# Multi-layer kernel on Trainium2: preparation and attention in one block, waiting per bank and buffer

## The edit

Both phases share one block, so each engine goes from its last job of preparation to its first of attention with no barrier. In its place stand single waits: the first user of a PSUM bank in attention waits for the last reader in preparation; the first queries and scores wait for the keys made; the first query of pair 1 waits for the last product of weights; the first load of weights and the first write to `pT_second` wait for the stores of weights to DRAM; SyncE, ahead of its attention jobs, waits for the last of six kinds of preparation jobs; ScalarE waits for the last product. The rotation of keys has its own buffer `p_rot1`. The first body puts its queries and scores on other banks. The wait for the stores of weights ahead of the stores of values 0 and 1 goes, and all semaphores of both phases exist at once.

```diff
--- before.py
+++ after.py
@@ -64,7 +64,7 @@
     nc.vector.memset(spots.next(), 0.0)
 
 
-def attention_prepare(nc, t, ins):
+def attention_prepare(nc, t, ins, block):
 
 
 
@@ -73,15 +73,15 @@
             return ctx.enter_context(nc.sbuf_tensor(name, shape, dt))
 
         def sem(name):
-            return ctx.enter_context(nc.semaphore(name))
+            return t.sem(name)
 
         heads, wout = sb("heads", [P, H, 5 * RANK]), sb("wout", [P, H, D])
         raw_in, raw_pe = sb("raw_in", [P, 2, KC, P]), sb("raw_pe", [P, PAIRS, 2, ROPE])
         wq = sb("wq_others", [P, PAIRS - 2, 2, WQ], F32R)
+        rot1, rot2 = sb("p_rot1", [P, NC2, QC]), sb("p_rot2", [64, NC2, QC])
         w_in = sb("w_in", [P, 2, 2, KC, P], F32R)
         xb = [x.rearrange("p (t d) -> p t d", d=D) for x in t.early_x]
         xTh, xTl = sb("xTh", [P, 2, KC, N], F32R), sb("xTl", [P, 2, KC, N], F32R)
-        rot1, rot2 = t.rot1, sb("p_rot2", [64, NC2, QC])
...
...
@@ -101,7 +101,6 @@
                  "prod_ps", "prod_high", "prod_low", "rope_high", "rope_low", "turned_high", "turned_low",
                  "u_rotated", "u_turned", "u_added", "u_high", "u_low")}
 
-        block = ctx.enter_context(nc.Block())
         x_v = ins["x"].rearrange("b (t p) d -> b p t d", p=P)
 
 
@@ -258,16 +257,25 @@
                 return 4 + SHARE_PJ.index(x) % 3
             return (1, 7, 0)[SHARE_PR.index(x) % 3]
 
+        def readers(y):
+
+            return {"xT_ps": lambda: [XL(*y[1:])], "values_ps": lambda: [VO(y[1])],
+                    "proj_ps": lambda: {"k": [R1(*y[1:3])], "q": [QL(*y[1:3]), R2(*y[1:3])],
+                                        "m": [U1(y[-1])], "t": [U2(0), U2(1)]}[y[3]],
+                    "prod_ps": lambda: [PL(y[1])]}[y[0]]()
+
         def user_before(x):
 
             for share, n in ((SHARE_T, 2), (SHARE_PJ, 3), (SHARE_PR, 3)):
                 if x in share and share.index(x) >= n:
-                    y = share[share.index(x) - n]
-                    return {"xT_ps": lambda: [XL(*y[1:])], "values_ps": lambda: [VO(y[1])],
-                            "proj_ps": lambda: {"k": [R1(*y[1:3])], "q": [QL(*y[1:3]), R2(*y[1:3])],
-                                                "m": [U1(y[-1])], "t": [U2(0), U2(1)]}[y[3]],
-                            "prod_ps": lambda: [PL(y[1])]}[y[0]]()
+                    return readers(share[share.index(x) - n])
             return []
+
+        t.wq_stored, t.kq_stored = wq_stored, kq_stored
+        t.bank_free = {bank(x): [done(y) for y in readers(x)] for x in TENSOR}
+        t.keys_made = [[done(f(b, c)) for f in (KL, QL) for c in range(NC2)] for b in range(2)]
+        t.first_queries = [done(UL(a)) for a in range(2)]
+        t.last_of = {x[0]: done(x) for order in (TENSOR, VECTOR, SCALAR, POOL) for x in order}
 
         def wq_of(h):
             return t.wqs[:, h // 2] if h < 4 else wq[:, h // 2 - 2]
@@ -359,7 +367,6 @@
             sp.wait_ge(*done(RL()))
             for pair in range(2, PAIRS):
                 store_wq(pair)
-            sp.wait_ge(wq_stored, 16 * (PAIRS - 2))
             for b in (0, 1):
                 store_values(b)
 
@@ -1016,7 +1023,7 @@
                             ALU.mult).then_inc(t.xn_ready, 1)
 
 
-def attention(nc, t, ins):
+def attention(nc, t, ins, block):
 
 
 
@@ -1160,8 +1166,8 @@
                         HIGH(0, 0), EXP(1, 0, 2), EXP(1, 0, 0), OHIGH(0)]
         POOL_FIRST = [ROT(1, 1), LOW(1, 1), ROT(1, 0), LOW(1, 0), ROT(0, 1), ROT(0, 0), LOW(0, 1), LOW(0, 0), OLOW(0)]
         SYNC_FIRST = [SWAP(1, 1), SWAP(1, 0), KEEP(0), SWAP(0, 1), SWAP(0, 0), SPREAD(0)]
-        BANK_FIRST = {Q(1, 1): 6, S(0, 1, 3): 2, S(0, 1, 1): 5, S(0, 0, 1): 6, S(0, 0, 3): 4, S(0, 1, 0): 1,
-                      S(0, 0, 0): 0, Q(1, 0): 7, S(0, 0, 2): 6, S(0, 1, 2): 5, Q(0, 1): 3, Q(0, 0): 5, S(1, 1, 1): 1,
+        BANK_FIRST = {Q(1, 1): 2, S(0, 1, 3): 7, S(0, 1, 1): 5, S(0, 0, 1): 2, S(0, 0, 3): 4, S(0, 1, 0): 1,
+                      S(0, 0, 0): 0, Q(1, 0): 6, S(0, 0, 2): 7, S(0, 1, 2): 5, Q(0, 1): 3, Q(0, 0): 5, S(1, 1, 1): 1,
                       S(1, 1, 2): 3, S(1, 1, 3): 6, S(1, 0, 3): 2, S(1, 0, 1): 0, S(1, 1, 0): 2, S(1, 0, 2): 0,
                       S(1, 0, 0): 2}
         AFTER_EXPERTS = [x for x in VECTOR if x[0] == "max" and x[1] == 1][2]
@@ -1404,13 +1410,20 @@
                     load_experts(nc, t, ins, 0, slice(1, 2))
 
             job = {"spw": keep_inverses, "spr": spread_inverses, "sw": swap}
+            for kind in ("proj_ps", "u_low", "x_normal", "scale_ready", "prod_low", "rope_low"):
+                sp.wait_ge(*t.last_of[kind])
 
             for r in BODIES:
                 if 1 <= r and r + 1 < LAST:
                     queries_of_second_half(r - 1)
                     if r <= 2:
                         sp.wait_ge(wq_kept[r - 1], 16)
+                    if r == 1:
+                        sp.wait_ge(t.wq_stored, 16 * (PAIRS - 2))
                     load_wq(r + 1)
+                if r == PAIRS:
+                    for stored in t.kq_stored:
+                        sp.wait_ge(stored, 64)
                 if r in (PAIRS, 2 * PAIRS, 3 * PAIRS):
                     scores_of(r - 1)
                     queries_of_second_half(r - 1)
@@ -1439,6 +1452,10 @@
         def _(pe):
             def run(r):
                 def banks_free(x):
+                    for bank in banks_of(x, r):
+                        if USERS[bank][0] == (x, r):
+                            for reader in t.bank_free[bank]:
+                                pe.wait_ge(*reader)
                     for y, rr in bank_users(x, r):
                         if y[0] == "s":
                             pe.wait_ge(e_done, count(of("exp", y), rr))
@@ -1451,6 +1468,9 @@
 
                 def keys_here(pair):
                     b = pair // PAIRS
+                    if pair in (0, PAIRS):
+                        for made in t.keys_made[b]:
+                            pe.wait_ge(*made)
                     if b >= 2 and pair % PAIRS == 0:
                         pe.wait_ge(keys_loaded[b % 2], 96)
 
@@ -1460,6 +1480,8 @@
                     keys_here(pair)
                     if pair >= 2:
                         pe.wait_ge(wq_loaded[pair % 2], 16 * (pair // 2))
+                    elif pair == 1:
+                        pe.wait_ge(*t.last_of["prod_low"])
                     banks_free(x)
                     rhs = t.xq[:, pair // PAIRS % 2, c * QC:(c + 1) * QC]
                     for wp in range(2):
@@ -1470,7 +1492,9 @@
                     _, c, a, j = x
                     kTh, kTl = t.kTh[:, r // PAIRS % 2, :], t.kTl[:, r // PAIRS % 2, :]
                     keys_here(r)
-                    if c > 0 or r > 0:
+                    if c == 0 and r == 0:
+                        pe.wait_ge(*t.first_queries[a])
+                    else:
                         pe.wait_ge(q_split, at_pair(LOW(c, a), r))
                     banks_free(x)
                     w, off = PW[c][j], place(c, j)
@@ -1601,6 +1625,7 @@
                 if r == LAST - 2:
                     router_weights_high(nc, t)
 
+            act.wait_ge(*t.last_of["prod_ps"])
             RAWS = [(x, r) for r in BODIES for x in scalar_body(r) if x[0] == "raw"]
             for r in BODIES:
                 run(r)
@@ -1626,6 +1651,10 @@
                     dve.wait_ge(e_done, count(EXP(c, a, j), r))
                     if r > 0:
                         dve.wait_ge(pv_done, last_of("p", c, r - 1))
+                    if r == 0 and c == 1:
+                        dve.wait_ge(t.wq_stored, 16 * (PAIRS - 2))
+                        for kind in ("proj_ps", "rope_high", "turned_high", "in_high", "k_low", "k_high"):
+                            dve.wait_ge(*t.last_of[kind])
                     nc.vector.transpose(pT[c][:, a, 0:w // S32, j * S32:(j + 1) * S32],
                                         probs[:, SLOT[EXP(c, a, j), r], 0:w].rearrange("p (b k) -> p b k", k=S32))\
                         .then_inc(p_turned, 1)
@@ -2097,7 +2126,9 @@
         t.cosT, t.mask, t.rot1 = shared("cosT", [P, N]), shared("mask_row", [P, N]), shared("rot1", [P, 2, QC])
         router_state(t, ins, shared, sem)
         t.values_stored, t.mask_loaded, t.mask_cleared = sem("values_stored"), sem("mask_loaded"), sem("mask_cleared")
-        with ExitStack() as at:
+        with ExitStack() as sems, ExitStack() as at:
+            t.sem = lambda name: sems.enter_context(nc.semaphore(name))
+
             def sb(name, shape, dt=F32):
                 return at.enter_context(nc.sbuf_tensor(name, shape, dt))
             with nc.sbuf_tensor("raw_third", [P, 2 * WQ], F32) as raw:
@@ -2108,8 +2139,9 @@
             t.sinT = sb("sinT", [64, N])
             t.w2h, t.w2l = sb("w2h", [P, PAIRS, D], F32R), sb("w2l", [P, PAIRS, D], F32R)
             early_experts(nc, t)
-            attention_prepare(nc, t, ins)
-            attention(nc, t, ins)
+            block = at.enter_context(nc.Block())
```

(2 more changed lines are left out.)

## The computation

```python
b, n, _ = x.shape                                     # x was layer-normed: 4, 1024, 256
q = x @ Wqa @ Wqb                                     # 16 heads of 128 (nope) + 64 (rope)
ckv = x @ Wkva                                        # 64 compressed + 64 rotary, shared by the heads
kv = compressed @ Wkvb                                # per head 128 of k_nope and 128 of v
q_pe, k_pe = _rope(q_pe), _rope(k_pe)
scores = jnp.einsum('bhnd,bhmd->bhnm', qf, kf) * scale
scores = jnp.where(causal, scores, jnp.finfo(scores.dtype).min)
attn = jax.nn.softmax(scores, axis=-1)
out = jnp.einsum('bhnm,bhmd->bhnd', attn, v)
x = x + out.transpose(0, 2, 1, 3).reshape(b, n, H * 128) @ Wout
x = x + _L0_ffn_ref(_layernorm(x), ...)               # 64 router logits, 8 groups of gate, up and down
```

## The kernel as it stood

| | before |
|---|---|
| median of 3 runs | 1628.61 us (1626.12 to 1631.35) |
| the profiled execution: its own time, its span | 1630.55 us, 1628.8 us |
| TensorE (PE) busy | 1538.3 us, 94% |
| VectorE (DVE) busy | 1157.9 us, 71% |
| GpSimd (POOL) busy | 933.3 us, 57% |
| ScalarE (ACT) busy | 800.5 us, 49% |
| last job of preparation, first of attention on TensorE | starts at 69.68 us, at 73.64 us |

### Profiler output for the unedited kernel

The page is one execution under the profiler, slowest core; times in us unless marked ns, Lnnn a source line. Parts: engine busy times, 40 slices in busy tenths (PEclk is TensorE's granted clock), DMA queues, the critical chain, the costliest instruction groups (busy, mean ns, idle before and its releaser), DMA issues. The chain is left out here.

```text
span 1628.8 us, 68019 instructions
## 1 busy us (share of the span) xinstructions
PE 1538.3 (94%) x29426; PEld 1283.5 (79%) x29426; DVE 1157.9 (71%) x2607; ACT 800.5 (49%) x1725; POOL 933.3 (57%) x787
## 2 busy tenths in 40 slices
PE   5889999999999999999999999997799999999998
PEld 4668787877778877777778778886688888888887
DVE  6868887888788778877788778878555455445442
ACT  5655555555556555555555555553333333333332
POOL 3666767766767766767666667774342442342322
PEclk9989999999999999999999999999899999999999
DMA  7442221112331112222112221112521222123020
GB/s 261 147 108 74 49 55 46 52 42 74 78 78 49 49 52 78 61 68 62 56 49 67 65 58 53 37 35 87 147 66 53 78 72 79 46 72 88 24 85 13
DMA packets 98744, 114.72 MB, mean 70 GB/s; under 512 B 37456, under 2 KB 61776, under 8 KB 98448
## 3 DMA queue, kind: packets, MB, share of 16 engines
q1 hardware_dynamic: 98448, 110.39, 24.0%
HBM read 78.74 MB, written 15.07 MB: 58 GB/s over the span
## 5 line engine op out<-in xcount | busy, mean ns | idle before, releaser
L1571 ACT ACTIVATE probs<-aps,nmax 128x896 f32<-128x896 f32 (+7 forms) x512 | 378.1, 740 | 413.3 <-DVE nmax L1619 401.7
L1619 DVE CUSTOM_DVE_ANT_0 aps<-aps,mask_row 128x896 f32<-128x896 f32 (+7 forms) x512 | 380.8, 759 | 127.5 <-PE aps L47 123.9
L1297 POOL TENSOR_TENSOR rot<-rot,sinT 64x512 f32<-64x512 f32 x126 | 160.3, 1272 | 289.1 <-DMA rot<-rot 289.1
L47 PE MATMUL aps<-kTh,qh 128*128 128x512 f32 (+3 forms) x768 | 291.0, 379 | 9.2 <-ACT probs L1571 4.2
L47 PE MATMUL aps<-pT_second,vrep 32*64 32x128 f32 (+1 forms) x15616 | 264.5, 261 | 24.5 <-issue 21.9
L2041 POOL TENSOR_TENSOR sg<-sg,mass_b 128x512 f32<-128x512 f32 x88 | 114.7, 1303 | 291.2 <-ACT sg L1939 290.8
L47 PEld LDWEIGHTS aps<-pT_second,vrep 32*64 32x64 f32 x15616 | 225.9, 131 | 64.1 <-issue 51.6
L1629 DVE STREAM_TRANSPOSE pT_second<-probs 128x896 f32<-128x896 f32 (+3 forms) x256 | 264.2, 1033 | 6.0 <-ACT probs L1571 5.9
L47 PE MATMUL aps<-kTl,qh 128*128 128x512 f32 (+3 forms) x768 | 259.9, 346 | 1.1 <-issue 1.1
L1987 DVE TENSOR_TENSOR act_sb<-fps,sg 128x512 f32<-128x512 f32 x88 | 60.6, 689 | 230.3 <-PE fps L47 179.6
L47 PE MATMUL aps<-kTh,ql 128*128 128x512 f32 (+3 forms) x768 | 222.6, 344 | 0.0
(11 more groups left out here) (205 smaller groups left out, 2917.2 us busy)
## 6 DMA issues: line engine op xcount, KB each, us to landing
linv_b<-inverses_scratch SPq DMA_DIRECT2D x128, 128.0 KB, 3.0
mass_b<-mass_scratch SPq DMA_DIRECT2D x64, 256.0 KB, 4.0
rot<-rot SPq DMA_DIRECT2D x252, 64.0 KB, 2.5
wqs<-wq_scratch SPq DMA_DIRECT2D x30, 256.0 KB, 3.7
mass_b<-mass_scratch SPq DMA_DIRECT2D x48, 96.0 KB, 3.9
raw_numbers<-in_x SPq DMA_DIRECT2D x8, 512.0 KB, 6.2
vrep<-values_scratch SPq DMA_DIRECT2D x16, 256.0 KB, 4.4
inverses_scratch<-linv_t SPq DMA_DIRECT2D x256, 1.0 KB
```

What stands on the lines that cost most here:

```text
L47: return nc.tensor.matmul(out, lhsT, rhs, start=start, stop=stop, skip_group_check=True)
L1297: eng.tensor_tensor(rot2[:, k, :], rot2[:, k, :], t.sinT[:, cols], ALU.mult).then_inc(q_turned, 1)
L1571: nc.scalar.activation(probs[:, SLOT[x, r], 0:w], sps[:, at:at + w], ACT.Exp, bias=nmax[:, c, a, j:j + 1], scale=-1.0, accum_out=lsum[:, c ...
L1619: nc.vector.tensor_tensor_reduce(out=s, in0=s, in1=mask[:, N - PW[c][j]:N], scale=-1.0, scalar=3.0e38, op0=ALU.add, op1=ALU.min, accum_out ...
```

## Forecast, written ahead of the run

TensorE, busy 94% of the span, was taken to carry a shift at the border to the end: 2.3 to 3.25 us plus some 0.7 us, about 3.6 us, from 1628.6 to 1625.0 us, range 1621.5 to 1628.3.

## Timing with the edit

The edit hardly moved the run time (-0.42%).

The changed kernel took 1621.48 us in the median of 17 runs (1614.06 to 1626.93), the kernel before 1629.47 us beside it (1625.06 to 1634.36). The ratio is 0.9958, 95% interval 0.9945 to 0.9970: faster by 0.42%, 6.8 us of 1629.5 (the two medians lie 8.0 us apart). Measured again later on another chip, it was 0.9968 (0.9951 to 0.9985). The forecast had 3.6 us; applied to the 1628.6 us that it started from, the ratio gives 1621.8 us, just inside the lower end of its range, and the gain is beyond the 0.3% that it held likelier not to be passed.

The account below looks back on a forecast made before the run.

Parts of the forecast that it names:

- TensorE's work moves up by 3.25 us at the border: Start of attention: without the barrier the first queries need only things long finished, so TensorE starts up to 3.25 us earlier.
- the swap and first rotation on GpSimd move up by 2.3 us: Start of attention: ScalarE's first copy of queries, the DMA swap and GpSimd's first rotation come 2.3 us earlier, rotation about 75.4 us.
- about 1 us back from the clock, for want of the gap: Scores after the border: TensorE's clock, 0.74 from 75 to 80 us, gives back about 1 us, partly hidden by rotation.
- up to 1 us from the other banks: First body: new banks free the one TensorE awaited 1.14 us at 80.26 us; up to 1 us where rotation isn't the limit.
- the sum, 3.6 us: Whole kernel: 2.3 us by rotation to 3.25 us by TensorE, plus some 0.7 us of clock and banks; about 0.2%.
- The likeliest case, within 0.3%: Whole kernel: time changes by no more than 0.3%, which would need 4.9 us to pass; chance 0.63.
- The way to the other side: Body 0: swap waits behind value stores and other transfers, first rotation comes later, 1634 us; slower had chance 0.05.

## Review

### Why the forecast had the mechanism and half the size

**Main cause.** The change gained 0.42% (6.8 us; 0.32%, 5.2 us, on another chip), by the traces through two things of like size in the first two pairs of attention. First, TensorE no longer idles 3.25 us at the border of the two blocks. With one block and all other parts of the change, but every engine made to wait for the others' last preparation jobs, the time was 2.3 us above the changed kernel on the same chip (-0.1 to 4.7), and on another chip 5.1 us (1.8 to 8.4) above the changed kernel with the old banks, which make no difference that can be told; and the third pair of heads started 68.6 us after the end of preparation instead of 65.7 (two traces each). Second, a hitch in the second pair is mostly gone: a stop of TensorE of about 2 us in the middle of its products of values, a swap that landed some 1.5 us late for GpSimd, and time at half clock around them. The three traces with two blocks and the list of instructions as before had 72.0, 69.4 and 72.2 us for that stretch, mean 71.2: that is 2.6 us above 68.6. The times agree: with all engines waiting as long as before, the kernel was still 0.16% faster than before in both measurements (0.9967 to 1.0000 and 0.9965 to 1.0002), 2.6 us. So 2.9 and 2.6 us add to 5.5, where the ratios say 5.2 to 6.8.

**The second gain is most likely a side effect of redundant waits.** The changed kernel asks for the keys' four semaphores at every query and score of the first pair, which makes TensorE's list 46 instructions longer and moves the places where its next 16 KB, 256 instructions, have to be there. All 195 stops by issue over 0.6 us later than 80 us, in eleven traces, stand at one place of such blocks of 256. With the waits asked only once the list is 12 longer than before. In the traces with the list as before or 12 longer, four of five had the stop by issue (1.75 to 2.31 us) with a load at 1297 to 1387 matmuls and weight loads; in the six with 46 or 48 more, none had it, and the load came at 1141 to 1169, with two blocks as with one. In the four it landed 2.0 to 2.7 us after the start of the 128 products, in the seven without the stop before that start or 0.1 us after it. In three of the five the load at this late place also falls on the DMA of GpSimd's swap: there the swap's second half took 3.46 to 3.76 us to land, and 2.03 to 2.40 us in the eight other traces. With the waits asked only once, all else as in the changed kernel, the time was 2.7 us higher on the same chip (0.5 to 4.8), and the trace of that run had a stop of 1.78 us.

The traces speak for the chain from the waits to the stop; that the stop accounts for those 2.7 us is not shown. Both executions traced of that kernel were 4.5 to 8.4 us faster than its median, one without the stop, and 1413.8 and 1415.9 us from the fifth pair on are among the shortest of all. The edit takes 72 instructions out of the whole program, so it moves the later loads as well, and that remains a rival for its 2.7 us. The test with two blocks and 46 more waits took 0.9991 of the time before (0.9973 to 1.0009), 1.4 us of which its own waits at the border cost: it neither shows nor excludes a gain of 2.6 us.

The page shows the longer list as well, by one load more. The lines for queue q8, first before, then after:

```profile
q8 instruction: 233, 3.82, 1.0%
```

```profile
q8 instruction: 234, 3.83, 1.0%
```

The stop ends 1.36 to 1.47 us after the late load has landed in the four traces that have it: before, the load ran from 107.36 to 108.88 us and TensorE went on at 110.24. The Trainium skill ("Runtime: NRT & Kernel Launch", section "Instruction fetch mechanics") says that each engine's instructions come in blocks of 16 KiB, 256 instructions, through a DMA queue of its own, at a cost mostly hidden, and that a taken branch breaks the prefetch when its target is outside the two blocks at hand. The traces agree on the size (3.82 MB in 233 loads), on the 256 (the place of the 195 stops) and on "mostly". By the rule on branches the block border could be to blame for the stop; the runs don't bear that out, since it was absent with two blocks and the longer list, and present with one block and the shorter one. Why the load comes late with the shorter list, in most executions and not in all, was not settled; nor was it tried to split the 2.6 us among stop, swap and clock.

**Step: TensorE's work moves up by 3.25 us at the border.** Right: it goes from its last transposes at 69.63 us straight to the queries at 70.27.

**Step: the swap and first rotation on GpSimd move up by 2.3 us.** Right in kind and nearly in size: 77.68 to 75.78 us, 1.90. The forecast took this chain to be what holds the first pair, and it does: the new idle time of 4.90 us ahead of TensorE's query at 81.55 us is named after ScalarE's exponential, but ScalarE had the cast of `qh` to do before it, and that waited 2.78 us for the rotation:

```profile
78.37 1.25 POOL L1306 TENSOR_TENSOR rot<-rot 64x512 f32<-64x512 f32 x1
...
79.66 0.62 ACT L1584 CAST qh<-rot 128x512 fp32r<-128x512 f32 x1 [2.78 <-POOL rot L1306]
```

**Step: about 1 us back from the clock, for want of the gap.** Missed in the first pair. The clock stood at 1.2 GHz for 6.8 us there before (74.2 to 77.6 and 84.4 to 87.9 us) and for 6.8 us after (79.9 to 86.7): the gap at the border went, a longer one 7 us later came in its place. TensorE, done early with its scores, only waited longer for the rotation.

**Step: up to 1 us from the other banks.** Missed. The wait of 1.14 us went into the one of 4.90. With the banks alone changed the ratio was 1.0010 (0.9995 to 1.0025), with everything changed but the banks 0.9949 (0.9928 to 0.9969).

**Step: the sum, 3.6 us.** This is the term that failed. The sum added what the border itself shows and stopped at the end of the first pair, where the change was 1.74 us ahead. It held the second pair as a constant. That pair had 3.6 us of stops by issue and a clock of 0.78 of full speed from 100 to 115 us in the trace; they were there to be read, and after the change no stop by issue is over 0.2 us and the clock is 1.00. The first rotation of the second pair moved from 109.98 to 104.42 us, by 5.56 us:

```profile
109.98 1.26 POOL L1297 TENSOR_TENSOR rot<-rot,sinT 64x512 f32<-64x512 f32 x1 [3.57 <-DMA rot<-rot]
```

```profile
104.42 1.27 POOL L1303 TENSOR_TENSOR rot<-rot,sinT 64x512 f32<-64x512 f32 x1 [1.84 <-DMA rot<-rot]
```

Of these 5.56 us, 1.73 are the shorter wait for the swap (3.57 against 1.84 us), 3.83 were there ahead of it. Part of it is chance of two executions: with nothing changed but the buffer for keys, and two blocks, the same rotation came at 106.42 us, and there the clock was full and the first of the two stops absent. The likeliest case, within 0.3%, therefore didn't come; the time was 0.42% lower.

**The way to the other side,** a swap held up behind stores and loads so that the first pair ends later, did not happen: the rotation that waits for the swap started 1.90 us earlier.

**The own buffer alone** gave nothing that can be told (0.9990, 0.9977 to 1.0004). It is what allows one block: the last use of the keys' buffer by GpSimd ends at 73.29 us, and ScalarE writes the queries' buffer from 71.96 us on.

### What to carry to other kernels

Where a barrier parts two phases, read for each engine when its last job ends and its first begins; the gain is that of the chain that starts latest (here ScalarE, DMA, GpSimd), and TensorE's larger head start partly turns into a longer wait behind it. Then look past the border, at idle times ended by "issue" and at the granted clock in the stretch that follows: in a list as dense as here, 256 small matmuls and weight loads in some 2 us, adding or removing a few dozen instructions, even fulfilled waits, can move a stop of 2 us in or out, and a late load of instructions can fall on a small transfer that an engine waits for. To tell such stops from others, count TensorE's instructions up to each: here they all had one remainder by 256. And take several traces: one execution was up to 8.4 us off the median of its kernel, more than the whole effect. So try a change of synchronization with the same count of instructions before its gain is put down to the waiting.

### What the runs showed of the hardware

TensorE's stops by issue stand at the edges of its 16 KB loads: counted in matmuls, weight loads and sequencer instructions, all 195 over 0.6 us later than 80 us, in eleven traces, come after 193 to 195 of a block of 256.

A 64 KB half of a swap lands some 1.5 us later when a 16 KB load of TensorE's instructions runs beside it for a microsecond or more (3.46 to 3.76 us against 2.03 to 2.40 for the second half of the first swap in the second pair). The whole program bears it out, by the medians of each of the eleven traces behind 80 us: halves of swaps beside which a load ran for at least 0.6 us of the time from 1.0 to 1.9 us behind their issue took 3.00 to 3.27 us, those with no load in that time 1.99 to 2.36. What else was in flight then was not separated.

Stops of TensorE by issue go on through the whole program. From the first exponential of the fifth pair of heads on, those over 0.6 us add up to 17.7 to 24.6 us in the eleven traces, and this rest of the program lasted 1413.8 to 1423.3 us; the two go together (correlation 0.80 over the eleven, kernels mixed), which by itself does not make one the cause of the other. This spread of 9.5 us is larger than the effect studied here, so a single trace of each kernel showed 9.2 us between them where the ratios say 5.2 to 6.8.
